# S4D's convolution kernel contracted on TensorE, its power steps and the weights' setup spread over the first batches

## The edit

- TensorE contracts the powers over the states. For each half of the channels it turns the 16 + 7 power tables (transposes of 128x128, in six fills of one PSUM bank, each copied out by ScalarE) and then multiplies, for each of 64 channels per fill, a 128x16 by a 128x7 table, in two fills. The 128 rows are 64 real and 64 imaginary parts. ScalarE copies each of these two fills out and stores it to DRAM (`kernel_rows`); the sync engine loads the whole back as `kt`. VectorE's `contract` is gone.
- The tables lie over weights that come late (`film` to `film_end`), so the last six chunks are split in pass 4, not in passes 2 and 3.
- GpSimd's power steps stand in passes 1 to 3 of its loop, VectorE's parameter steps in pass 1, ScalarE's in pass 2.
- The 22 constants and `bo` are issued by the sync engine, most of them behind seven weight chunks; ScalarE issued them before. There are seven stages for chunks, four before.

```diff
+        film = top[0]
         ufi = pair(128, (2, 2 * D))
         ufo = pair(128, (2, 2 * D))
         u1 = pair(128, (2, HID))
         u2 = pair(128, (8, D))
+        film_end = top[0]
...
+        w = [film]
+        s4v = carve(128, (PBS + 1, 2, NST), F32, w)
+        s4u = carve(128, (PA, 2, NST), F32, w)
+        p1 = carve(128, (8, NST), F32, w)
+        p2 = carve(128, (8, NST), F32, w)
+        s4vT = carve(128, (PBS, 128), F32, w)
...
# sync engine
+            for n in range(1, 7):
+                chunk(n)
+            sp.dma_start(X[:, 2:NB, :], t["x"][2:NB].rearrange("b t d -> t b d")).then_inc(s_x, 16)
+            for dst, src in consts:
+                sp.dma_start(dst, src).then_inc(s_const, 16)
...
+            for n in range(NEARLY + 2, NCHUNK):
+                chunk(n)
+            sp.wait_ge(s_lo, NCHUNK)
+            sp.dma_start(dft_k, t["dft"][4:8].rearrange("m p k -> p m k")).then_inc(s_dftk, 16)
+            sp.wait_ge(s_kx, 16 * 4)
+            sp.dma_start(kt, kd).then_inc(s_dftk, 16)
+            for j in range(3, NB):
...
# TensorE
+            def s4d(h, f):
+
+                if f or h:
+                    pe.wait_ge(s_s4k, h * S4_FILLS + f)
+                else:
+                    pe.wait_ge(s_lo, WEIGHT_DONE["L0_ffn_w2"])
+                if f == 0:
+                    pe.wait_ge(s_s4p, (h + 1) * S4P_HALF)
+                if f < 6:
+                    src = s4v if f < 4 else s4u
+                    first = 4 * f if f < 4 else 4 * (f - 4)
+                    for k in range(first, min(first + 4, PBS if f < 4 else PA)):
+                        n = nc.tensor.transpose(bank(BK_C, 128, 128, (k - first) * 128),
+                                                src[:, k].rearrange("p a b -> p (a b)"), identf)
+                else:
+                    for p in range(64):
+                        c = (f - 6) * 64 + p
+                        n = mm(bank(BK_C, PBS, PA, p * PA), s4vT[:, :, c], s4uT[:, :, c], start=True, stop=True)
+                n.then_inc(s_s4t, 1)
...
# in the loop: s4d(0, 0) to s4d(0, 7) in pass 3, s4d(1, 0) to s4d(1, 7) in pass 4, one or two between two steps
...
# ScalarE
+            def s4d(h, f):
+                act.wait_ge(s_s4t, h * S4_FILLS + f + 1)
+                if f < 4:
+                    copy(s4vT[:, 4 * f:4 * f + 4, :], halves(bank(BK_C, 128, 512), 4)).then_inc(s_s4k, 1)
+                elif f < 6:
+                    k, n = 4 * (f - 4), min(4, PA - 4 * (f - 4))
+                    for r, sign in ((0, 1.0), (NST, -1.0)):
+                        i = copy(s4uT[r:r + NST, k:k + n, :], halves(psum[r:r + NST, BK_C, 0:n * 128], n), sign)
+                    i.then_inc(s_s4k, 1)
+                else:
+                    q = h * 2 + f - 6
+                    if q:
+                        act.wait_ge(s_kx, 16 * q)
+                    copy(kx, bank(BK_C, PBS, 64 * PA).rearrange("r (p a) -> r a p", a=PA)).then_inc(s_s4k, 1)
+                    act.wait_ge(s_s4k, h * S4_FILLS + f + 1)
+                    act.dma_start(kd.rearrange("(a r) p -> r a p", r=PBS)[:, :, q * 64:q * 64 + 64], kx).then_inc(s_kx, 16)
...
-            for dst, src in consts:
-                act.dma_start(dst, src).then_inc(s_const, 16)
...
# GpSimd
-            for k in range(11):
-                powers(0, k)
...
# in its loop: powers(0, 0..2) in pass 1, (0, 3..9) in pass 2, (0, 10) and (1, 0..10) in pass 3
...
# VectorE
-            def contract(h, a, n):
-
-                n0 = (h * PA + a) * 3
-                if n == 0:
-                    dve.wait_ge(s_s4p, (h + 1) * S4P_HALF)
-                    if n0:
-                        dve.wait_ge(s_s4c, h * PA + a)
-                    tt(p1, vr[:, 0:PBS, :], ur[:, a:a + 1, :].to_broadcast([128, PBS, NST]), ALU.mult).then_inc(s_s4d, 1)
-                if n == 1:
-                    tt(p2, vi[:, 0:PBS, :], ui[:, a:a + 1, :].to_broadcast([128, PBS, NST]), ALU.mult).then_inc(s_s4d, 1)
-                if n == 2:
-                    dve.wait_ge(s_s4d, n0 + 2)
-                    tt(p1, p1, p2, ALU.subtract).then_inc(s_s4d, 1)
-                if n == 3:
-                    dve.wait_ge(s_s4d, n0 + 3)
-                    V_.tensor_reduce(kpow[:, h, a * PBS:(a + 1) * PBS], p1, AX_X, ALU.add).then_inc(s_s4c, 1)
...
# its chunk(2) to chunk(14) stay in pass 2, chunk(15) to chunk(20) are in pass 4
```

More of the change, by code:

```diff
@@ L141, in build @@
         dtc = carve(128, (2,), F32)
-        kpow = carve(128, (2, T), F32)
+        s4 = {n: carve(128, (2, NST), F32) for n in ("zr", "zi", "dr", "di")}
+        kx = carve(PBS, (PA, 64), F32)
         ctx_sb = carve(GC, (GJ, 256), F32)
@@ L208, in build @@
         assert top[0] <= SB
+        stage = [carve(128, (CHUNK,), F32, [SB - 4 * CHUNK * k]) for k in range(1, 6)]
+        assert SB - 20 * CHUNK >= work_c
         w = [work]
-        stage = [carve(128, (CHUNK,), F32, w) for _ in range(2)]
+        stage += [carve(128, (CHUNK,), F32, w) for _ in range(2)]
         assert w[0] <= work_c
-        w = [work_c]
-        s4 = {n: carve(128, (2, NST), F32, w) for n in ("zr", "zi", "dr", "di")}
-        dead = w[0]
+        w = [film]
         s4.update({n: carve(128, (2, NST), F32, w) for n in
                    ("ar", "ai", "cr", "ci", "re", "im", "th", "k", "s", "sh", "e1", "mr", "t1", "t2")})
[L217 to L228, removed]
+        w = [film]
+        s4v = carve(128, (PBS + 1, 2, NST), F32, w)
[3 more added lines that the diff above has]
+        s4vT = carve(128, (PBS, 128), F32, w)
+        assert w[0] <= film_end
+        s4uT = carve(128, (PA, 128), F32, [coef_at])
         w = [kept]
@@ L311, in build @@
         s_const = sem("constants_loaded")
-        s_stage = [sem(f"weight_staged_{k}") for k in range(4)]
+        s_stage = [sem(f"weight_staged_{k}") for k in range(7)]
         s_hi = sem("weight_high_part")
@@ L382, in stage_of @@
         def stage_of(n):
-            return n if n < 4 else n % 2
+            return n if n < 7 else 3 + (n - 7) % 4 if n < NEARLY else 2 * ((n - NEARLY) % 2)
         def freed_by(n):
-            return n - 4 if n < 6 else n - 2
+            return max((k for k in range(n) if stage_of(k) == stage_of(n)), default=None)
         def chunk_view(n):
@@ L581, in build @@
         x_rl, x_rl_0 = b_xb, NB
+        s_z0, s_z0_0 = s_s4, 80
+        r_st, r_st_0 = d_vm8, 8 * NB
         s_aux, s_aux_0 = s_x, 16
-        x_wd = [s_stage[0:3], [s_stage[3], sem("e_up_loaded_1"), sem("e_down_loaded_1")]]
-        x_wd_0 = [[staged_count(max(n for n in range(NCHUNK) if stage_of(n) == k)) for k in range(3)], [staged_count(3), 0, 0]]
+        x_wd = [s_stage[0:3], s_stage[3:6]]
+        x_wd_0 = [[staged_count(max(n for n in range(NCHUNK) if stage_of(n) == 3 * e + k)) for k in range(3)] for e in range(2)]
         BK_T, BK_O, BK_C, BK_S = 6, 7, 3, 4
@@ L658, in chunk @@
             def chunk(n):
-                if n >= 4:
+                if freed_by(n) is not None:
                     sp.wait_ge(s_lo, freed_by(n) + 1)
@@ L668, in clear_rows @@
                              ).then_inc(s_z0, 16)
+            sp.dma_start(X[:, 0:2, :], t["x"][0:2].rearrange("b t d -> t b d")).then_inc(s_id, 16)
+            sp.dma_start(identf, t["ident"][:, 0:128]).then_inc(s_id, 16)
+            sp.dma_start(bo_r, t["L0_xattn_bo"].partition_broadcast(T)).then_inc(s_id, 16)
+            sp.dma_start(ldt, t["L1_xattn_log_dt"]).then_inc(s_s4, 16)
+            for n, k in (("L1_xattn_A_re", "ar"), ("L1_xattn_A_im", "ai"), ("L1_xattn_C_re", "cr"), ("L1_xattn_C_im", "ci")):
+                sp.dma_start(s4[k], t[n].rearrange("(h p) n -> p h n", p=128)).then_inc(s_s4, 16)
             chunk(0)
             context(0)
[L672 to L675, removed]
+            for n in range(1, 7):
[3 more added lines that the diff above has]
+                sp.dma_start(dst, src).then_inc(s_const, 16)
+            for n in range(7, 9):
+                chunk(n)
             mask(0)
-            for n in range(4, 10):
-                chunk(n)
+            chunk(9)
             context(1)
-            for n in range(10, NCHUNK):
+            for n in range(10, NEARLY + 2):
                 chunk(n)
             mask(1)
-            for j in range(2, NB):
+            context(2)
+            mask(2)
+            for n in range(NEARLY + 2, NCHUNK):
+                chunk(n)
+            sp.wait_ge(s_lo, NCHUNK)
[3 more added lines that the diff above has]
+            for j in range(3, NB):
                 context(j)
                 mask(j)
[L686 to L690, removed]
+                if j < 15:
+                    clear_rows(j - 3)
             sp.wait_ge(c_xo, NB)
@@ L942, in c_spectrum @@
                 if b == 0:
[L943 to L947, removed]
+                    pe.wait_ge(s_dftk, 32)
                     for q in range(2):
-                        pe.wait_ge(s_kr, 1 + q)
+                        if q:
+                            pe.wait_ge(s_kr, 1)
```

(156 more changed lines are left out.)

324 lines of the change are left out of this document (104 added, 220 removed).

## The program it belongs to

```python
def s4d(x, log_dt, A_re, A_im, C_re, C_im, D_skip):       # L = 112, D = 256, 64 states
    dt = jnp.exp(log_dt)
    A = A_re + 1j * A_im
    C = C_re + 1j * C_im
    dtA = dt[:, None] * A
    dC = C * (jnp.exp(dtA) - 1.0) / A
    powers = jnp.exp(dtA[:, :, None] * jnp.arange(L))
    K = 2.0 * jnp.einsum('dn,dnl->dl', dC, powers).real
    n = 2 * L
    Kf = jnp.fft.rfft(K, n=n, axis=-1)
    xf = jnp.fft.rfft(x, n=n, axis=1)
    y = jnp.fft.irfft(xf * Kf.T[None], n=n, axis=1)[:, :L]
    return y + x * D_skip

x = x + xattn0(layernorm(x), ctx, Wq, Wk, Wv, Wo, bo)     # 16 heads of 64
x = x + ffn0(layernorm(x), ...)                           # layernorm, quantized linear, gelu, layernorm, quantized linear
x = x + xattn1(layernorm(x), ctx, ...)                    # top-32 attention, then:
#     c_t = attention output
#     y = s4d(film_in(layernorm(x), c_t)); y = film_out(y, c_t); xt = x + y
#     xt = xt + gelu(layernorm(xt) @ W1 + b1) @ W2 + b2; result layernorm(xt)
x = x + moe(layernorm(x), ...)                            # one shared expert, two of eight routed
```

## The kernel as it stood

| | before |
|---|---|
| time, median of three runs | 1642.97 us |
| profiled execution: time, span | 1648.74 us, 1646.9 us |
| PE (TensorE) busy | 1321.6 us, 80% |
| DVE (VectorE) busy | 1174.8 us, 71% |
| ACT (ScalarE) busy | 782.7 us, 48% |
| POOL (GpSimd) busy | 529.2 us, 32% |
| granted TensorE clock, mean | 0.903 of full speed |

### One profiled run, no edit

How to read it: one execution, slowest core, us unless ns; L and a number is a source line. 1 busy time by engine, 2 the same in 40 slices (tenths; PEclk the granted TensorE clock), 3 DMA queues, 4 the chain that set the end, 5 groups by cost and what they waited for, 6 DMA issues and landing times.

```text
span 1646.9 us, 28699 instructions
## 1 busy us (share of the span) xinstructions
PE 1321.6 (80%) x9786; PEld 969.6 (59%) x9786; DVE 1174.8 (71%) x2921; ACT 782.7 (48%) x1781; POOL 529.2 (32%) x711
## 2 busy tenths in 40 slices
PE   0166279999999999999999999999653368899960
PEld 0045157677777777777777777777543235555540
DVE  3188298798898898898898888887862677333323
ACT  1044145575675765775775775773321235233320
POOL 0711511233333332332342342332332460211116
PEclk9987589999999999999999999997756569999995
DMA  9032001101101101101101100000001244111114
GB/s 211 13 98 88 0 2 47 44 1 44 44 2 43 44 2 44 44 1 44 44 2 43 44 2 12 3 1 1 1 1 50 91 143 155 43 52 53 52 43 120
DMA packets 80124, 72.89 MB, mean 44 GB/s; under 512 B 15024, under 2 KB 69856, under 8 KB 79984
## 3 DMA queue, kind: packets, MB, share of 16 engines
q1 hardware_dynamic: 71792, 55.68, 11.5%
q0 software_dynamic: 4752, 11.93, 2.4%
q10 hardware_dynamic: 3440, 3.43, 1.0%
HBM read 45.21 MB, written 25.82 MB: 43 GB/s over the span
## 4 chain that ended last, share of the span: by engine, by line
PE 67%; DVE 13%; POOL 8%; issue 6%; ACT 2%; DMA 2%; ACTq 1%; SPq 0%; DVEq 0%; POOLq 0%
PE psum L717 9%; PE psum L819 8%; PE psum L718 8%; PE psum L719 8%; PE psum L737 7%; PE psum L796 6%; POOL arena L1590 5%; DVE arena L1836 4%; DVE arena L1839 4%; PE psum L728 3%; PE psum L729 3%; PE psum L910 2%; PE psum L1202 2%; PE psum L1204 2%; PE psum L1203 2%
## 5 line engine op out<-in xcount | busy, mean ns | idle before, releaser
L1590 POOL TENSOR_TENSOR arena<-arena 112x256 f32<-112x256 f32 (+8 forms) x512 | 379.8, 752 | 754.7 <-DVE arena L1833 529.8
L1250 ACT ACTIVATE arena<-psum 125x336 f32<-125x336 f32 (+12 forms) x833 | 382.2, 492 | 475.3 <-PE psum L737 217.9
L717 PE MATMUL psum<-arena 128*128 128x112 f16 (+8 forms) x1452 | 377.9, 281 | 51.8 <-DVE arena L1836 23.9
L718 PE MATMUL psum<-arena 128*128 128x112 f16 (+8 forms) x1452 | 373.8, 277 | 0.0
L719 PE MATMUL psum<-arena 128*128 128x112 f16 (+8 forms) x1452 | 372.4, 277 | 0.0
L737 PE MATMUL psum<-arena 112*125 112x112 f32 (+2 forms) x1136 | 192.2, 286 | 139.1 <-DVE arena L1833 82.1
L1839 DVE SCALAR_TENSOR_TENSOR arena<-arena 112x256 f32<-112x256 f32 (+7 forms) x315 | 228.9, 740 | 64.8 <-DMA arena<-routed_outputs,arena 34.1
L737 PEld LDWEIGHTS psum<-arena 112*125 112x125 f32 (+2 forms) x1136 | 157.7, 183 | 166.0 <-issue 88.0
L717 PEld LDWEIGHTS psum<-arena 128*128 128x128 f16 (+2 forms) x1452 | 171.1, 118 | 134.8 <-issue 76.8
L1836 DVE TENSOR_TENSOR arena<-psum,arena 112x512 f32<-112x512 f32 (+7 forms) x255 | 141.5, 558 | 123.4 <-ACT arena L1250 95.2
L819 PEld LDWEIGHTS psum<-arena 125*112 125x112 f32 x1536 | 181.5, 184 | 49.8 <-issue 35.1
(11 more groups left out here) (114 smaller groups left out, 1703.7 us busy)
## 6 DMA issues: line engine op xcount, KB each, us to landing
routed_rows<-arena SPq DMA_DIRECT2D x12, 1280.0 KB, 6.5
arena<-in_e_gate_dram SPq DMA_DIRECT2D x9, 512.0 KB, 3.9
arena<-in_e_up_dram SPq DMA_DIRECT2D x9, 512.0 KB, 4.9
arena<-in_e_down_dram SPq DMA_DIRECT2D x9, 512.0 KB, 6.5
arena<-in_ctx_dram SPq DMA_DIRECT2D x16, 281.2 KB
routed_outputs<-arena SPq DMA_DIRECT2D x35, 128.0 KB, 1.7
arena<-in_L_ffn_w_dram SPq DMA_DIRECT2D x4, 512.0 KB, 4.2
arena<-in_L_xattn_W_dram SPq DMA_DIRECT2D x4, 512.0 KB, 3.8
```

Source lines behind the costliest of these rows:

```text
L717: mm(o, lh[0], rh[0], start=first, stop=False)
L718: mm(o, lh[0], rh[1], start=False, stop=False)
L1250: return nc.scalar.activation(o, i, ACT.Copy, scale=scale)
L1590: return nc.gpsimd.tensor_tensor(o, a, b, op)
```

## Expected

S4D's set-up work, not TensorE, was taken to bound the first 265 us. Gaps and contraction, 137 us at most, less 60 us for TensorE's work and moved chunks, leave 77, taken as 75: 1568 us, range 1535 to 1605.

## Timing with the edit

The edit saved 4.3% of the run time.

The kernel after takes 1573.68 us, the median of four runs from 1571.85 to 1575.54, beside 1644.64 us for the kernel before: a ratio of 0.9572 (95% interval 0.9548 to 0.9596), 71.0 us less. The forecast was 1568 us with a range of 1535 to 1605.

A forecast was written before the change was run, and what follows sets the result against it.

The forecast's parts named there:

- The main cause stated: First 265 us: S4D set-up work binds, not TensorE; two stretches of 36 and 33 us hold almost only GpSimd's power steps.
- the gain from the contraction: Between the two early gaps: VectorE's 42 products and sums and 14 reductions, 68.1 us, would mostly go.
- TensorE's new work: S4D on TensorE: 35 us for 256 small matmuls, some 20 us for 46 transposes and 16 rounds of fill and copy.
- 137 us at most: Early stages: upper limit of what the change removes, two gaps of 36 and 33 us plus 68 us of contraction.
- six weight chunks moved into a later pass: Six chunks go into a pass that TensorE fills for 76.55 of 80 us; estimated cost 5 us.
- The forecast's bound: Small float32 matmuls on TensorE: at most 266 ns each, as the 64-column one, 68 us for 256; half was estimated.
- the 77 us that the forecast had before rounding to 75: Whole kernel: net saving, 137 us removed less 60 us of new cost.
- The forecast's way to lose: First batches stop for GpSimd at every new bank, small matmuls cost over 266 ns: about 1665 us; slower had chance 0.02.
- the two stops: First batches: two new stops of 40 us, counted with 100 us of matmuls towards about 1665 us.

## Review

### Why the prediction was right, and where its terms were not

The kernel after took 1573.7 us where 1568 was forecast, in a range of 1535 to 1605. The main cause stated was the right one, but the gain from the contraction was put some 39 us too high, TensorE's new work some 16 us too high, and one gain was missing.

**The cause, confirmed.** The kernel before had two early stretches, 40 to 77 us and 160 to 195 us, in which GpSimd computed powers of S4D's kernel and TensorE did nothing. VectorE waited 33.9 us and 34.2 us for GpSimd there. The forecast counted the two at 36 + 33 = 69 us. With the power steps alone left out, the kernel before took 1577.0 us instead of 1645.6: 68.6 us. The change wins this time by running the same steps beside the first batches. This is the main cause of the 71 us.

**The contraction was mis-sized.** The forecast counted the 68.1 us of VectorE's contraction in full, as if VectorE were the only bound of the passes around it. Shrunk alone it gave 29.9 us (1615.8 us), and 29.4 us on top of the removed power steps (1577.0 to 1547.6 us). The profile before pointed there: the contraction lay in two stretches, of 83 us with TensorE busy for 61.11 us and of 70 us with 55.86 us, so TensorE was idle 22 + 14 = 36 us in them. The weak step is "137 us at most" (the gaps and the contraction together) taken as nearly the gain; with both left out the kernel before was 98.0 us faster. The 36 us are an estimate and not a strict bound, as TensorE's busy time is not fixed: the same 693 records ahead of the first score matmul took 111.2 us in the kernel before (mean clock 0.76) and 100.4 us with both left out (0.90).

**TensorE's new share was mis-sized the other way.** The forecast put it at 55 us, 35 for 256 small matmuls and 20 for transposes and rounds through one bank, with 5 more for six weight chunks moved into a later pass. With the transposes and small matmuls left out of the kernel after, and the copies and most rounds with them, it took 1535.2 us instead of 1573.7, so the share costs 38.5 us. The small matmuls are 26.3 us of that (one wide matmul per fill in their place: 1547.4 us), the transposes and rounds the other 12. The forecast's bound was the 266 ns of a 64-column matmul; that is one of the two overlapping records that such a matmul leaves, and what it occupies is 253 ns, so the bound of 68 us held nearly as it was. The small ones occupy 69 ns each, 17.7 us, half of the 35 estimated. Of the 26.3 us, 17.7 less 3.8 is this busy time; for the remaining 12 the traces offer the granted clock: 0.50, 1.2 GHz, from 164 to 184 us, where the kernel with wide matmuls held 1.00. This last link is not isolated, and the clock elsewhere moves by as much: of two kernels that both have the small matmuls and this low stretch, one had TensorE busy for 1344.0 us and the other, with ScalarE issuing the constants, for 1329.3. The Trainium skill, TensorE: Matmul & The Clock Gate, says under "What's actually happening" that "the default state is throttled, and activity releases the throttle". The trace agrees in the stretch of 160 to 195 us before, with no matmul and a clock of 0.52. In the stretch of 40 to 77 us, also without a matmul, the record says 1.00, but the first matmuls behind it run as at the lower level (93 ns apart, see the last section), so this stretch does not speak against it.

**The missing term.** The kernel after without TensorE's share is 12.4 us faster than the kernel before with neither power steps nor contraction (1535.2 and 1547.6 us). The change also starts the first batch's work earlier: the main run of matmuls begins at 29.6 us in the one and at 48.7 us in the other, and the first score matmul of the top-32 attention starts 18.6 us earlier. By the last score matmul 10.0 us of that are left: the stretch between the two is 8.6 us longer, and the six moved weight chunks fall into its start. Whether they are the reason was not tested; the forecast had 5 us for them. In the kernel before, ScalarE issued the constants from 15.85 to 38.7 us, and VectorE waited 17.0 us for ScalarE's first weight work behind that. But with the issue alone put back into the kernel after, the main run still began at 29.0 us; ScalarE was held for 15.4 us there, the first score matmul came 3.5 us later, and the kernel took 1580.4 us, 6.7 us more, with overlapping intervals. So the 12 us are measured as a whole, and how they divide between the issue and the rest of the new order at the start stays open.

**The sum.** 98.0 + 12.4 - 38.5 = 71.9 us is 1645.6 less 1573.7. The three terms are differences between the same four kernels, so they must add up to that, and the sum tests nothing; it only shows how the gain is made up. Against the 77 us that the forecast had before rounding to 75, the errors were -39 (gaps and contraction), +16.5 (transposes and small matmuls) and +17.4 (a net gain of 12.4 at the start where -5 stood for the moved chunks), and they cancel to about 5 us. The forecast time was good partly by luck.

**The fear that did not come true.** The forecast's way to lose was slow power steps under a busy VectorE, and first batches that stop at each bank of the new path. TensorE waited 4.1 us for ScalarE ahead of the transposes and 0.8 us ahead of the small matmuls, no wait for GpSimd stands among its waits from 28 to 235 us, and GpSimd's busy time rose only from 529.2 to 533.3 us. The time of about 1665 us given for it comes out if the two stops cost 40 us together and the 20 us of transposes and rounds are counted in (1643 - 137 + 40 + 100 + 20 = 1666); with 40 us for each it would be some 40 us more.

### What to carry to other kernels

Work on inputs that all batches share, done ahead of the loop on a slow engine, can cost its whole length if a step of the loop stands behind it in that engine's queue, as here, where the two stretches of 36 and 33 us were worth 68.6 us; spread into the first passes it ran beside them. Work taken off the busiest engine of a stretch is worth about what the next busy engine is idle there: here 68 us of VectorE gave 30, and the windows of the profile showed 36 us of idle TensorE beforehand. When work moves to another engine, price both ends by what each stretch has left. Price it by leaving it out, too: TensorE's new instructions were busy for 25 us and cost 38.5 us.

### What the runs showed of the hardware

A float32 matmul of a 128x16 table by a 128x7 one takes 69 ns with its weight load, 17.7 us for 256, and was as long at either level of the granted clock. Windows of the kernel after, each one fill of 64 of them:

```profile
104.48:108.85 4.37, 4.37 (x129) 4.35 (x128) 0.00 (x0) 1.20 (x5) 3.58 (x11) 1.00 0.02 4
164.40:168.80 4.40, 4.32 (x128) 4.32 (x128) 0.00 (x0) 0.58 (x2) 0.00 (x0) 0.51 0.02 4
```

Both take 4.4 us, at clocks of 1.00 and 0.51, and show 128 records, 34 ns each. What the low clock costs falls on the wider matmuls behind them: two float32 ones of 375 columns took 1.45 us at 0.50, against 0.79 us at 1.00. The Trainium skill, TensorE: Matmul & The Clock Gate, under "Wait — 56ns, not 53.3ns?", states that start-to-start never falls below about 25 ns however few the columns; the 34 ns here, the same at either clock, agree with a cost of that kind, but each includes a weight load, so they do not show that floor by itself.

The first fill also shows the clock lower behind a burst in which TensorE was busy without a pause: 1.00 in the 4.37 us of the burst, 0.76 in the 7.1 us behind it.

```profile
108.85:115.96 7.11, 7.11 (x43) 5.05 (x40) 1.56 (x2) 2.12 (x4) 1.12 (x3) 0.76 0.02 4
```

Ahead of and just behind the first matmuls the recorded clock cannot be taken at its word. In the kernel before it is 1.00 from the first microsecond on, through 77 us without a matmul. The row of the first matmuls and two of the matmuls in it:

```profile
80.00:82.00 2.00, 2.00 (x24) 1.00 0.01 3
80.00 0.30 PE L718 MATMUL psum<-arena 128*128 128x112 f16 x1
80.09 0.30 PE L719 MATMUL psum<-arena 128*128 128x112 f16 x1
```

They start 93 ns apart (24 in 2.15 us) and last 0.30 us, as the same kind does at a recorded 0.50 in the kernel after (176.18 and 176.27 us, 0.30 us each). At a recorded 1.00 further on, in the kernel after, they start 50 ns apart and last 0.21 us:

```profile
160.01 0.21 PE L729 MATMUL psum<-arena 128*128 128x112 f16 x1
160.06 0.21 PE L730 MATMUL psum<-arena 128*128 128x112 f16 x1
```
